# Attention operands in two float32r parts on row halves, 1024-key maxima, compact layer matrices

**Profiler page.** How to read it: one execution, slowest core, us unless ns; L and a number is a source line. 1 busy time by engine, 2 the same in 40 slices (tenths; PEclk the granted TensorE clock), 3 DMA queues, 4 the chain that set the end, 5 groups by cost and what they waited for, 6 DMA issues and landing times.

```text
span 285.7 us, 6036 instructions
## 1 busy us (share of the span) xinstructions
PE 269.0 (94%) x2350; PEld 146.5 (51%) x2350; DVE 212.0 (74%) x449; ACT 180.7 (63%) x347; POOL 44.9 (16%) x92
## 2 busy tenths in 40 slices
PE   6998899999999999999999999999999888889895
PEld 5553344555455554555555555555544676548521
DVE  5589999888888888888888888888211482238853
ACT  2653657778777787777877777877886332118720
POOL 9394351011010110101111011010100000000151
PEclk9999999999999999999999999999999999999999
DMA  6565000406262060000000000000000000000002
GB/s 216 207 160 133 0 3 0 185 4 145 59 133 52 6 222 6 0 4 3 1 3 1 4 1 5 5 0 4 2 2 1 2 0 2 0 0 3 0 2 73
DMA packets 6185, 11.81 MB, mean 41 GB/s; under 512 B 1937, under 2 KB 3545, under 8 KB 5593
## 3 DMA queue, kind: packets, MB, share of 16 engines
q1 hardware_dynamic: 6156, 11.42, 14.1%
HBM read 8.18 MB, written 3.23 MB: 40 GB/s over the span
## 4 chain that ended last, share of the span: by engine, by line
PE 79%; DVE 14%; ACT 3%; issue 1%; DMA 1%; POOL 0%; SPq 0%; DVEq 0%; ACTq 0%; POOLq 0%
PE psum L447 22%; PE psum L432 21%; PE psum L390 16%; DVE negmax_half L878 8%; PE psum L620 3%; PE psum L320 2%; PE psum L347 2%; PE psum L529 1%; PE psum L409 1%; DMA wqk_sb<-in_wqk 1%; PE psum L538 1%; PE psum L601 1%; PE psum L456 1%; ACT probs L763 1%; PE psum L562 1%
## 5 line engine op out<-in xcount | busy, mean ns | idle before, releaser
L878 DVE TENSOR_REDUCE negmax_half<-psum 128x1 f32<-128x512 f32 x256 | 159.4, 682 | 18.5 <-PE psum L390 18.4
L763 ACT ACTIVATE probs<-psum 128x512 f32<-128x512 f32 x256 | 141.1, 598 | 41.9 <-PE psum L432 41.5
L432 PE MATMUL psum<-qop,kop 99*128 99x256 bf16 x512 | 90.1, 274 | 1.2 <-ACT probs L763 0.6
L390 PE MATMUL psum<-kop,qop 96*128 96x512 bf16 x256 | 77.9, 380 | 2.2 <-DVE negmax_half L878 1.6
L432 PEld LDWEIGHTS psum<-qop,kop 99*128 99x128 bf16 x512 | 42.7, 97 | 58.1 <-ACT probs L763 21.6
L447 PE MATMUL psum<-probs,v_aug 128*32 128x256 f32 x1024 | 68.3, 385 | 0.0
L447 PEld LDWEIGHTS psum<-probs,v_aug 128*32 128x32 f32 x1024 | 26.8, 109 | 23.9 <-ACT probs L763 10.2
L390 PEld LDWEIGHTS psum<-kop,qop 96*128 96x128 bf16 x256 | 25.0, 98 | 13.3 <-DVE negmax_half L878 7.6
L669 POOL CAST max_part<-negmax 128x8 bf16<-128x8 f32 x16 | 3.1, 191 | 154.3 <-issue 146.2
L706 POOL TENSOR_TENSOR qop<-probs,qop 128x512 f32<-128x512 f32 x5 | 6.4, 1272 | 70.9 <-ACT probs L836 70.8
L456 PE MATMUL psum<-cbf_sb 128*128 128x256 bf16 x124 | 14.8, 272 | 0.0
(11 more groups left out here) (159 smaller groups left out, 192.9 us busy)
## 6 DMA issues: line engine op xcount, KB each, us to landing
parts_scratch<-part SPq DMA_DIRECT2D x10, 256.0 KB, 2.5
qop<-parts_scratch SPq DMA_DIRECT2D x9, 192.0 KB
kop<-parts_scratch SPq DMA_DIRECT2D x9, 192.0 KB
vt_sb<-in_vt SPq DMA_DIRECT2D x1, 1024.0 KB, 4.8
sel_sb<-in_sel SPq DMA_DIRECT2D x1, 576.0 KB, 5.1
x_sb<-in_x SPq DMA_DIRECT2D x1, 512.0 KB, 3.3
q_pair<-in_q_pairs SPq DMA_DIRECT2D x1, 512.0 KB, 5.6
qop<-parts_scratch SPq DMA_DIRECT2D x3, 144.0 KB
```

The lines of the kernel that those rows point to most:

```text
L390: last = nc.tensor.matmul(psum[:, bank, :], qop[0:MAX_ROW, b, g * HG + j, qb * QB + t * P:qb * QB + (t + 1) * P], kop[0:MAX_ROW, b, g * HG ...
L432: last = nc.tensor.matmul(psum[:, ST_BANKS[s % len(ST_BANKS)], i * QB:(i + 1) * QB], kop[0:SCORE_ROWS, b, h, mt * P:(mt + 1) * P], qop[0:S ...
L763: nc.scalar.activation(probs[:, u % P_RING, 2 * pair:2 * pair + 2, :], psum[:, ST_BANKS[s % len(ST_BANKS)], :].rearrange("p (i n) -> p i n ...
L878: V.tensor_reduce(negmax_half[:, i, c, k:k + 1], psum[:, bank, :], AX_X, ALU.max, negate=True).then_inc(S["slot_free"], 1)
```

**Starting point.**

- median of 3 runs: 286.19 us (285.94 to 286.39)
- profiled execution, its own time: 287.52 us
- its span: 285.7 us
- PE (TensorE) busy: 269.0 us (94%)
- PEld (weight loads) busy: 146.5 us (51%)
- DVE (VectorE) busy: 212.0 us (74%)
- ACT (ScalarE) busy: 180.7 us (63%)
- POOL (GpSimd) busy: 44.9 us (16%)
- between 40 and 220 us: PE / DVE / ACT: 178.8 / 147.2 / 138.8 us of 180
- from 220 to 286 us: PE / DVE / ACT: 55.6 / 33.4 / 22.2 us of 66
- first exponential starts at: 28.44 us
- chain that ended last: PE 79%, DVE 14%, ACT 3%

**Task.**

```python
q, k, v = proj(Wq, bq), proj(Wk, bk), proj(Wv, bv)          # (2, 8, 1024, 8)
attn = softmax(einsum('bhnd,bhmd->bhnm', q, k) * scale, axis=-1)
out = einsum('bhnm,bhmd->bhnd', attn, v)                    # then Wo, group norm, + x
for i in range(4):                                          # layers, 8 heads of 64 x 64
    Z = Z + sum_j attention(V[i, j], Q[i, j], Z) / 8        # (Z Q Z^T)(Z V^T) / n
router_probs = softmax(t @ router_w + router_b)             # top 2 of 8
t = t + sum_k top_p[k] * expert_out[top_i[k]]
```

**Patch.**

- Queries and keys of the attention are held in two float32r parts instead of three bfloat16 parts. A head's operand has 32 rows (four combinations of parts by eight channels) and two rows of maxima, and two heads lie in one tile, one on partitions 0 to 63 and one on 64 to 127. A matmul reads one half.
- A block is two heads by 512 queries. A unit is still 128 keys by 1024 pairs, and there are still 128.
- A unit of the maxima is one head's 128 queries by 1024 keys, in two banks, reduced by one instruction.
- TensorE's order goes by runs of two units, in which scores of one row half stand beside maxima of the other. When the maxima are done, one exponential takes 1024 elements.
- The rows of maxima go by one transfer within the chip's memory instead of by way of DRAM. The first operands are built by matmuls with repeated weights instead of by selection matmuls. The output copies pass through ScalarE and the normalising multiplication goes to GpSimd.
- The layer matrices are 128 x 64 (the images on two row halves) instead of 128 x 128 block diagonals, with a matmul for each image. The gate broadcasts read row halves. The projection of the first 512 tokens comes before the last units' values are all in, and the small steps of norms and router are reordered.

```diff
-HG = 4
...
-BLOCKS = [(b, g, qb) for b in range(B) for g in range(NG) for qb in range(N // QB)]
+PP = H // 2
+BLOCKS = [(b, pp, qh) for b in range(B) for pp in range(PP) for qh in range(HALVES)]
 UNITS = TT * len(BLOCKS)
-PAIRS = HG // 2
+HT = NH // P
...
+SPLIT = 2
+OPERAND_LOADS = 10
+COMBOS = SPLIT * SPLIT
+HEAD_AT = 64
+TOP_ROW = COMBOS * DH
+HALF_ROWS = 64
+SCORE_ROWS = TOP_ROW + SPLIT
...
+TOGETHER = 2
+RUNS = UNITS // TOGETHER
+RUNS_OF = TT // TOGETHER
+LEAD = TT + 2
+CATCH_UP = (0,)
...
-        qop = sb("qop", [P, B, H, N], BF16)
-        kop = sb("kop", [P, B, H, N], BF16)
...
+        qop = sb("qop", [P, B * PP, N], F32R)
+        kop = sb("kop", [P, B * PP, N], F32R)
...
+        def max_of(v):
+
+            blk, k = divmod(v, TT)
+            return blk, k // 2, 1 - k % 2
+
+        def scores_of(g):
+
+            a, b = TOGETHER * g, TOGETHER * g + 1
+            return [(a, 0), (b, 0), (a, 1), (b, 1)] if max_jobs(g) else [(a, 0), (a, 1), (b, 0), (b, 1)]
...
             def max_rows(i):
 
-                b, g, qb = BLOCKS[i]
-                sp.wait_ge(S["slot_free"], jobs_until("max_t", i))
-                sp.dma_start(max_dram[i], max_row[:, i % 2, :]).then_inc(S["max_out"], 16)
-                sp.wait_ge(S["max_out"], 16 * (i - DIRECT + 1))
-                sp.dma_start(qop[MAX_ROW:SCORE_ROWS, b, g * HG:(g + 1) * HG, qb * QB:(qb + 1) * QB],
-                             max_dram[i].rearrange("(s j t) n -> s j (t n)", s=PARTS, j=HG)).then_inc(mrow_in[i % 2], 16)
-
+                b, pp, qh = BLOCKS[i]
+                sp.wait_ge(S["st_done"], st_index["max_t", i, 0] + 1)
+                for h in range(2):
+                    at = HEAD_AT * h + TOP_ROW
+                    sp.dma_start(qop[at:at + SPLIT, b * PP + pp, qh * NH:(qh + 1) * NH].bitcast(F32),
+                                 max_row[h * SPLIT * HT:(h + 1) * SPLIT * HT, i % 2, :]).then_inc(mrow_in[i % 2], 16)
...
+            def max_half(v, c):
+
+                blk, t, h = max_of(v)
+                b, pp, qh = BLOCKS[blk]
+                at = slice(HEAD_AT * h, HEAD_AT * h + HALF_ROWS)
...
+                last = nc.tensor.matmul(psum[:, 2 * (v % 2) + c, :],
+                                        qop[at, b * PP + pp, qh * NH + t * P:qh * NH + (t + 1) * P],
+                                        kop[at, b * PP + pp, c * NH:(c + 1) * NH], start=True, stop=True)
+                if c == HALVES - 1:
+                    last.then_inc(S["slot_full"], 1)
...
+                last = nc.tensor.matmul(psum[:, bank, :], kop[at, b * PP + pp, mt * P:(mt + 1) * P],
+                                        qop[at, b * PP + pp, qh * NH:(qh + 1) * NH],
+                                        start=True, stop=True)
...
+                    scores(*s[0])
+                    if g:
+                        max_half(jobs[0], 0)
+                    scores(*s[1])
+                    if g:
+                        max_half(jobs[0], 1)
+                    if g:
+                        values(TOGETHER * (g - 1))
+                    if block_of_rows(g) is not None:
+                        maxima_to_rows(block_of_rows(g))
+                    max_half(jobs[1], 0)
+                    scores(*s[2])
+                    max_half(jobs[1], 1)
+                    scores(*s[3])
...
+            def by_image(bank, left, right):
+
+                for b in range(B):
+                    last = nc.tensor.matmul(psum[image(b), bank, 0:C], left[image(b), :], right[image(b), :],
+                                            start=True, stop=True, skip_group_check=True)
+                return last
...
-                    nc.tensor.matmul(psum[:, 6, 0:P], gram[:], w_l[:], start=True, stop=True).then_inc(S["u_full"], 1)
-                    nc.tensor.matmul(psum[:, 7, 0:P], w_l[:], tt_l[:] if l else ident,
-                                     start=True, stop=True).then_inc(S["tt_full"], 1)
+                    by_image(6, gram, w_l).then_inc(S["u_full"], 1)
+                    by_image(7, w_l, tt_l if l else eye2_sb).then_inc(S["tt_full"], 1)
                     pe.wait_ge(S["u_ready"], l + 1)
-                    nc.tensor.matmul(psum[:, 5, 0:P], w_l[:], u_l[:], start=True, stop=True).then_inc(S["gram_full"], 1)
+                    by_image(5, w_l, u_l).then_inc(S["gram_full"], 1)
...
+                nc.tensor.matmul(psum[:, GB_BANKS[i % len(GB_BANKS)], :], select[rows, k, :],
+                                 gate_t[rows, c * NH:(c + 1) * NH], start=True, stop=True).then_inc(S["gb_full"], 1)
...
+                V.tensor_reduce(negmax[:, i, h * HT + t:h * HT + t + 1],
+                                psum[:, bank:bank + 2, :].rearrange("p a n -> p (a n)"), AX_X, ALU.max,
+                                negate=True).then_inc(S["slot_free"], 1)
...
+                if kind == "unit":
+                    act.wait_ge(S["pv_done"], n - P_RING + 1)
+                    last = nc.scalar.activation(probs[:, n % P_RING, :, :], psum[:, bank:bank + 2, :], ACT.Exp, scale=SCALE)
+                elif kind == "scores":
+                    if n >= P_RING:
+                        act.wait_ge(S["pv_done"], n - P_RING + 1)
+                    last = nc.scalar.activation(probs[:, n % P_RING, h, :], psum[:, bank, :], ACT.Exp, scale=SCALE)
...
```

**Predicted.** The prediction took TensorE to bound the loop, with VectorE and ScalarE close behind. From 286 us it took 18 for the loop, 4 for the start and 11 for the end, giving 253 us, range 240 to 270.

**Effect.** The kernel now needs 11.1% less time.

The changed kernel takes 254.2 us (median; 254.0 to 254.7) against 286.1 us: 0.889 of the time before, 95% interval 0.887 to 0.890. The span of the profiled execution fell from 285.7 to 252.4 us; the one of the kernel before took 287.5 us, 1.4 us more than its median, so that gains read from the two traces add up to 33.3 us and not to 31.9.

The account below looks back on a forecast made before the run.

Parts of the forecast that it names:

- scores and maxima run side by side on the two row halves: In the loop: scores and maxima overlap on opposite row halves if float32r streams like bfloat16, so TensorE needs about 0.95 us a unit.
- the feared forms: In the loop: float32r at half the bfloat16 rate and row halves not overlapping; both give about 380 us; chance of slower 0.09.
- full rate without overlap: In the loop: float32r streams like bfloat16 but the halves do not overlap; loop left as it is, about 271 us.
- the feared half rate: In the loop: float32r matmuls at half the bfloat16 rate, like float32 values; with overlap about 271 us, without about 380 us.
- TensorE needs about 0.95 us a unit and stops being the limit: In the loop: with overlapped scores and maxima and unchanged values, TensorE falls to about 0.95 us a unit, no longer the limit.
- 682 ns for 512 elements: In the loop: VectorE's maxima instruction at 682 ns, two a unit before; from it, about 1.2 us estimated for 1024 elements.
- The 18 us for the loop: Loop gain: 16 blocks at 10.8 us each instead of 11.92 give 18 us.
- 10.8 us a block: Loop block length: ScalarE near 10.3 us with exponentials and copies, plus bubbles from TensorE waiting in order, instead of 11.92 us.
- 9.9 us and not 4: Start of the kernel: the first maxima, placed at 17.79 us before the change, start some 4 us sooner.
- 5.6 us and not 11: Behind the loop: 5 us from the layers and about 6 us from the other parts, 11 us in the sum.
- 4.7 us of the 5: Layers behind the loop: matmuls for each image on row halves shorten every layer by about 1.2 us, 5 us in all.
- the 6 us for all the rest: Behind the loop, outside the layers: final products, gate broadcasts and reordered small steps give about 6 us more.

**Why the time was predicted right, and which steps were not.**

**The main cause, as forecast: scores and maxima run side by side on the two row halves.** TensorE paced the loop before and paces it now, and a steady block fell from 11.92 to 10.59 us. In the changed kernel two float32r matmuls of 512 columns on opposite halves take 0.23 us together, as long as one alone takes when both are put on the same half, and with all instructions kept but this order the kernel took 306.2 us (one run) instead of 254.2. Neither of the feared forms came: 0.23 us for 512 columns is the rate that the bfloat16 matmuls had (0.43 us for two), and the halves do overlap. The forecast had priced full rate without overlap at 271 us; the run with that order shows that this was far too low. It also compared the feared half rate with float32 values: the trace has two records for a float32 matmul, each at about half the rate, so that 512 columns took 0.99 us in the final product of the layers, over four times as long and not twice. The Trainium skill (TensorEngine Tiling (Array Packing), Available Configurations) lists two tiles of 64 rows by 128 columns as a mode of the array; the trace agrees, with the 0.00 us that the second of a pair adds.

**The step that failed: "TensorE needs about 0.95 us a unit and stops being the limit".** It needs 1.23 us for a unit (128 keys by 1024 pairs of head and query) and is still the limit. With maxima over half the keys and exponentials of half the elements a block took 10.43 us instead of 10.59. With the values in bfloat16 the block fell to 9.65 us and the kernel to 245.4 us. The missing 0.28 us are the switch between values (the product with the probabilities) and scores: 0.20 us more for the first pair after values (0.43 against 0.23), and 0.57 us of values a unit where 16 in a row took 1.00 us for two. With the values of two units put together, on top of the halved maxima and exponentials, the 0.43 us came only behind values and transposes, and the kernel went from 250.9 to 247.4 us. Before the change the switch came once in two units, and the trace of that kernel showed it:

```profile
113.16 0.22 PE psum L432 x2
113.38 1.00 PE psum L447 x16
114.38 0.33 PE psum L432 x2
```

Two score matmuls took 0.33 us right after values and 0.22 us otherwise. The forecast put all of a block that scores, maxima and values left over, 0.96 us, down to transposes; the chain has 0.41 us of them (0.16 and 0.25), and the rest is 0.11 us at each of five places, four behind values and one behind a transpose. Now the switch comes in every unit and costs more. Its cause is not shown. It is not the float32 type of the values: with values in bfloat16 the second pair after them still starts 0.34 us behind the first (105.46 and 105.80 us), as in the changed kernel (120.46 and 120.80 us). Part of it may be the load of weights: 184 ns for 128 columns of float32r against 97 ns of bfloat16. No run separated that from the change of tiling. The Trainium skill (TensorE: Matmul & The Clock Gate, Weight-path perf modes — Fast Weight Load (FWL) and DoubleRow) has it that the fast load of weights is for types other than float32; the two durations fit that, if float32r counts as float32. The Trainium skill (TensorEngine Tiling (Array Packing), PSUM Bottleneck) warns that after a fourfold speed-up of TensorE the copy out of PSUM may become the limit; here, with two halves, it has not, as halving the work of both engines that read PSUM saved 3 us.

**The price of a maxima instruction was read from the wrong column.** The forecast took 682 ns for 512 elements as what VectorE pays. But 256 of them kept it busy for 159.4 us, 0.62 us each, and that was to be read from the same row. (Its 1.2 us for 1024 elements was right: 128 of them kept VectorE busy for 155.3 us, 1.21 us each.) With two instructions of 512 put back in place of the one of 1024, the kernel took 255.4 us, not clearly more than 254.2. The 1024-key maxima are not where the time came from.

**The 18 us for the loop came out right by two errors.** 10.8 us a block had been put together as ScalarE's 10.3 us and some bubbles; 10.59 us was measured, and it is TensorE's eight times 1.23 us and 0.7 us of transposes and small matmuls. ScalarE was busy for 9.2 us of a block (83.3 of the 96 us from 60 to 156 us): its exponentials of 598 ns overlap too. TensorE's unit was put 0.28 us too short and ScalarE's block 1.1 us too long, and that the two met near the right block is luck. Blocks 1 to 15 gave 17.9 us. The steady ones gave 1.33 us each and not 1.12, but the first of them only 0.4 us, because it waits for GpSimd to clear the second image's operands.

**The start gave 9.9 us and not 4.** The first maxima do come 3.8 us earlier (10.29 against 14.06 us; the forecast named 17.79 us, which is only where the chain joins them). But the forecast left block 0 at the pace of the later ones. Before the change the maxima ran 11 units ahead of the scores at first and 15 from the end of block 0 on, as four units were caught up there; now they are 10 ahead, then 12. From 27.45 to 44.08 us the chain of the kernel before consisted of VectorE's maxima almost alone, while ScalarE waited:

```profile
27.45 7.78 DVE negmax_half L878 x13
...
35.34 4.87 DVE negmax_half L878 x8
```

From first exponential to the end of block 0 it took 20.2 us, now 15.8. The wider maxima are not the reason: with two instructions put back, block 0 ended at 39.15 instead of 38.78 us. That fewer units are caught up is the likely one; no run tested it.

**The end gave 5.6 us and not 11.** The layers came out as forecast: from the first product of tokens with tokens to the final product of the layers it took 19.9 us and now 15.2, 4.7 us of the 5. A layer took 4.47 us, and now 3.34 us where nothing else stands in it; the first two take 3.7 and 3.6 us, because the transposes that stood ahead of the layers (0.87 us) have moved into them. What failed is the 6 us for all the rest, which gave 0.9. Where a 128-row block-diagonal product becomes two of 64 rows that overlap, the columns to stream stay as many: the final product of the layers took 1.98 us and now 1.93 us. It paid where the columns halved as well, 128 to 64: such a step of a layer fell from 0.50 to 0.36 us. The stretch from the last copy to the first product of tokens took 13.3 us and now 13.8, and the step from the gates to the end gave 0.8 us (17.6 to 16.8). The broadcasts did fall (0.54 to 0.37 us), but then TensorE waits for the multiplication:

```profile
239.89 0.37 PE psum L763 x2
240.26 0.05 DVE early L1345
240.31 0.08 issue
240.40 0.05 DVEq L1344
240.45 0.41 issue
240.86 0.69 DVE early L1345
```

This is the chain of the changed kernel in the experts. Before, that stretch was TensorE almost from end to end. The surplus at the start (6 us) and the shortfall at the end (5 us) cancelled, and so the sum of 33 us was right to about 1 us. That is luck, not a forecast that held in its parts.

**What to carry to other kernels.**

When matmuls of at most 64 rows alternate between two halves of the array, check the chain for second members that add 0.00 us, and count the switches between differently tiled matmuls as an item of their own: here they took 0.28 us a unit, while the overlap saved 0.45 (with scores and maxima on the same half a unit took 1.68 us instead of 1.23). When a chain's named pieces leave a rest, add up the rest too: here it held the price of the switch. Before naming the next limit, price each engine by busy time over count, not by the mean of one instruction. Splitting a block-diagonal product by rows saved nothing here where its streamed columns did not shrink too.

**What the runs showed of the hardware.**

The granted clock stayed at 1.00 in the changed kernel's loop, but not with values in bfloat16. These are that kernel's stretches around the first drop (length, PE, PEld, DVE, ACT, POOL, then the granted clock, the DMA share and GB/s):

```profile
38.00:42.00 4.00, 2.63 (x22) 1.27 (x22) 3.63 (x4) 3.10 (x7) 3.94 (x2) 1.00 0.01 2
42.00:44.00 2.00, 0.91 (x9) 0.42 (x9) 0.00 (x0) 0.43 (x2) 1.80 (x6) 1.00 0.00 0
44.00:48.00 4.00, 4.00 (x30) 1.68 (x28) 3.58 (x3) 3.33 (x7) 0.02 (x1) 0.60 0.29 71
48.00:52.00 4.00, 4.00 (x26) 1.82 (x24) 3.46 (x4) 3.19 (x7) 0.29 (x1) 0.50 0.77 255
```

From 38 to 44 us TensorE had been busy for 3.5 of 6 us, while GpSimd cleared the second image's operands. It then ran at half the clock (1.2 of 2.4 GHz), with the loop's work waiting for it, until about 55 us (from 52 to 56 us the mean was 0.62). The changed kernel waits at the same place (1.11 us busy of the 2 us from 42 to 44) and kept its clock of 1.00 behind it. Part of what the shorter values gave was lost again there: the two blocks in which this fell took 12.70 and 10.90 us instead of 9.65, where the changed kernel took 11.55 and 10.59.
